# A block tokenizer with a pooling group's 16 members adjacent in memory

**Trace summary.** The page is one execution under the profiler, slowest core; times in us unless marked ns, Lnnn a source line. Parts: engine busy times, 40 slices in busy tenths (PEclk is TensorE's granted clock), DMA queues, the critical chain, the costliest instruction groups (busy, mean ns, idle before and its releaser), DMA issues.

```text
span 632.1 us, 5962 instructions
## 1 busy us (share of the span) xinstructions
PE 506.9 (80%) x1976; PEld 322.8 (51%) x1976; DVE 514.6 (81%) x845; ACT 153.1 (24%) x330; POOL 232.5 (37%) x226
## 2 busy tenths in 40 slices
PE   5999499592605957889699799999996977867977
PEld 5888488481504423476577333232232555546754
DVE  0999999999999999767688577777774299999890
ACT  0023320310401130134400233333332133222221
POOL 1065831903701163017800444444441025145441
PEclk9999899697767897979879999999999566897996
DMA  8964224000008400000100000000000000000000
GB/s 330 418 242 151 115 65 201 1 0 0 0 1 355 181 1 0 1 0 2 33 1 1 0 2 1 0 0 0 0 0 1 0 1 1 1 0 17 10 26 17
DMA packets 7241, 34.35 MB, mean 54 GB/s; under 512 B 1321, under 2 KB 3249, under 8 KB 4401
## 3 DMA queue, kind: packets, MB, share of 16 engines
q1 hardware_dynamic: 5360, 32.05, 12.8%
q10 hardware_dynamic: 1856, 1.99, 0.9%
HBM read 32.99 MB, written 1.05 MB: 54 GB/s over the span
## 4 chain that ended last, share of the span: by engine, by line
DVE 62%; PE 16%; issue 8%; POOL 5%; ACT 5%; DMA 4%; SPq 1%; DVEq 0%; POOLq 0%; ACTq 0%
DVE pooled L864 8%; DVE pooled L854 6%; DVE pooled L848 4%; PE ps L1231 4%; PE ps L1421 4%; DMA arena<-in_x 4%; DVE arena L1068 3%; POOL arena L348 3%; PE ps L1331 3%; DVE bst L780 2%; DVE arena L906 2%; DVE cst L1077 2%; PE ps L1513 2%; ACT arena L659 2%; DVE xn L800 1%
## 5 line engine op out<-in xcount | busy, mean ns | idle before, releaser
L1267 PE MATMUL ps<-arena 128*128 128x256 f32 x512 | 113.1, 383 | 6.4 <-DMA arena<-in_x 6.4
L1267 PEld LDWEIGHTS ps<-arena 128*128 128x128 f32 x512 | 98.5, 193 | 20.1 <-DMA arena<-in_x 6.4
L348 POOL TENSOR_TENSOR arena<-arena,pooled 128x2048 f32<-128x2048 f32 x16 | 72.6, 4576 | 94.3 <-DVE pooled L864 59.5
L1231 PE MATMUL ps<-projw,pooled 128*128 128x256 f32 x96 | 30.5, 491 | 50.8 <-ACT pooled L569 50.8
L1421 PE MATMUL ps<-arena,h0T 128*64 128x512 f32 x256 | 61.0, 598 | 0.4 <-ACT h0T L672 0.4
L864 DVE TENSOR_REDUCE pooled<-arena 128x128 f32<-128x2048 f32 x16 | 57.5, 3659 | 0.0
L587 ACT ACTIVATE arena<-arena 128x2048 f32<-128x2048 f32 x16 | 30.6, 1916 | 96.5 <-POOL arena L348 96.5
L1231 PEld LDWEIGHTS ps<-projw,pooled 128*128 128x128 f32 x96 | 24.2, 257 | 57.0 <-issue 52.3
L854 DVE TENSOR_REDUCE pooled<-arena 128x512 f32<-128x8192 f32 x3 | 43.1, 14373 | 0.0
L848 DVE TENSOR_REDUCE pooled<-arena 128x512 f32<-128x8192 f32 x3 | 42.9, 14290 | 0.0
L1331 PE MATMUL ps<-high,x_high_low 128*128 128x512 f32 x128 | 40.7, 431 | 1.7 <-ACTq L645 0.8
(11 more groups left out here) (188 smaller groups left out, 872.5 us busy)
## 6 DMA issues: line engine op xcount, KB each, us to landing
arena<-in_x SPq DMA_DIRECT2D x15, 1024.0 KB, 10.9
arena<-in_lstm_w SPq DMA_DIRECT2D x1, 4096.0 KB, 22.3
arena<-in_convw SPq DMA_DIRECT2D x3, 1024.0 KB, 13.2
arena<-in_experts SPq DMA_DIRECT2D x1, 2048.0 KB, 7.8
arena<-in_w_gu SPq DMA_DIRECT2D x1, 1408.0 KB, 10.8
arena<-in_convw SPq DMA_DIRECT2D x2, 512.0 KB, 5.2
arena<-in_x SPq DMA_DIRECT2D x2, 512.0 KB, 6.3
attw<-in_attw SPq DMA_DIRECT2D x1, 1024.0 KB, 31.0
```

The source lines that it names most:

```text
L348: pool.tensor_tensor(dev[:, n % 4], xin[:, c % 2, :, cc, r0:r0 + P], bc(mean[:, c % 2, cc * CR + r0:cc * CR + r0 + P].unsqueeze(1), [P, BS ...
L1231: ins = e.matmul(dst, w, x, start=(i == 0), stop=(i == len(pairs) - 1))
L1267: ins = e.matmul(ps[:, 2 * (c % 2) + o, 0:CR], convw[:, k, cc, o * P:(o + 1) * P], xin[:, c % 2, k, cc], start=(k == 0 and cc == 0), stop= ...
```

**Old kernel.**

| | before |
|---|---|
| median time | 634.49 us |
| time of the profiled execution | 633.94 us |
| its span | 632.1 us |
| VectorE busy | 514.6 us (81%) |
| TensorE matmul busy | 506.9 us (80%) |
| GpSimd busy | 232.5 us (37%) |
| ScalarE busy | 153.1 us (24%) |
| convolution matmuls (line 1267), 512 of them | 113.1 us |
| GpSimd's subtraction of the mean (line 348), 16 times | 72.6 us, 4,576 ns each |
| ScalarE's squares (line 587), 16 times | 30.6 us, 1,916 ns each |

**Reference program.**

```python
blocks = x.reshape(B, nb, bs, D)                       # bs = 16, D = 256
conv_out = jnp.einsum('bnkd,odk->bno', blocks, conv_w) + conv_b
mean = blocks.mean(axis=2, keepdims=True)
std_pool = jnp.sqrt(((blocks - mean) ** 2).sum(axis=2) / (bs - 1))
max_pool = blocks.max(axis=2)
combined = jnp.concatenate([conv_out, std_pool, max_pool], axis=-1)
h = combined @ proj_w.T + proj_b                       # then a layer norm and a position table
```

**Patch.** The buffers of `x` and of the deviations are ordered by half, block and member, so that the 16 members of a pooling group are adjacent. The convolution takes every 16th number as its moving operand, a step of 64 bytes. All engines now work by pieces of 128 blocks and one half; the convolution runs through one input half after the other, and a half of a buffer is loaded again when its own readers are done. The special first chunk of VectorE is gone, and the convolution's weights come in four parts by input half.

```diff
-        xin = arena[:, 0:16384].rearrange("p (s k c r) -> p s k c r", s=2, k=BS, c=DC)
+        xin = arena[:, 0:16384].rearrange("p (s c r k) -> p s c r k", s=2, k=BS, c=DC)
...
-        dev = arena[:, 24576:32768].rearrange("p (b k r) -> p b k r", b=4, k=BS)
+        dev = arena[:, 24576:32768].rearrange("p (b r k) -> p b r k", b=4, k=BS)
...
+        def piece(n):
+
+            return n // 4, n // 2 % 2, n % 2 * P
...
+            def load_x(n):
+                c, cc, r0 = piece(n)
+                if c >= 2 and n % 2 == 0:
+                    sp.wait_ge(conv_half, 2 * (c - 2) + cc + 1)
+                    sp.wait_ge(max_ready, n - 6)
+                    sp.wait_ge(dev_ready, n - 6)
+                sp.dma_start(xin[:, c % 2, cc, r0:r0 + P], a["x"][c, cc, r0 // P]).then_inc(x_in[c % 2][n % 4], 16)
+
+            load_x(0)
+            load_convw(0)
+            load_x(1)
+            load_convw(1)
...
                     pool.tensor_tensor(
-                        dev[:, n % 4], xin[:, c % 2, :, cc, r0:r0 + P],
-                        bc(mean[:, c % 2, cc * CR + r0:cc * CR + r0 + P].unsqueeze(1), [P, BS, P]),
+                    dev[:, n % 4], xin[:, c % 2, cc, r0:r0 + P],
+                    bc(mean[:, c % 2, cc * CR + r0:cc * CR + r0 + P].unsqueeze(2), [P, P, BS]),
...
-                link(e.tensor_reduce(s, xin[:, c % 2].rearrange("p k c r -> p (c r) k"), AX_X, ALU.add))
...
+            def sums_maxima(n):
+                c, cc, r0 = piece(n)
+                e.wait_ge(x_in[c % 2][n % 4], 16 * (c // 2 + 1))
+                m, xs = mean[:, c % 2, cc * CR + r0:cc * CR + r0 + P], xin[:, c % 2, cc, r0:r0 + P]
+                links(e.tensor_reduce(m, xs, AX_X, ALU.add), False)
+                if n % 4 == 0 and c >= 2:
                     e.wait_ge(proj_ready, c - 1)
+                e.tensor_reduce(comb[:, c % 2, 4 + cc, r0:r0 + P], xs, AX_X, ALU.max).then_inc(max_ready, 1)
+                e.wait_ge(dve_chain, count[0])
+                e.tensor_scalar(m, m, 1.0 / BS, None, ALU.mult).then_inc(mean_ready, 1)
...
+            for n in range(4 * CH):
+                sums_maxima(n)
+                if n >= 2:
+                    square_sums(n - 2)
+            square_sums(4 * CH - 2)
+            square_sums(4 * CH - 1)
...
+                for cc in range(DC):
+                    e.wait_ge(x_in[c % 2][2 * cc], 16 * (c // 2 + 1))
+                    e.wait_ge(x_in[c % 2][2 * cc + 1], 16 * (c // 2 + 1))
+                    for k in range(BS):
+                        if c == 0 and k % 8 == 0:
+                            e.wait_ge(convw_in[2 * cc + k // 8], 16)
                         for o in range(DC):
                             ins = e.matmul(ps[:, 2 * (c % 2) + o, 0:CR], convw[:, k, cc, o * P:(o + 1) * P],
-                                           xin[:, c % 2, k, cc], start=(k == 0 and cc == 0),
+                                           xin[:, c % 2, cc, :, k], start=(k == 0 and cc == 0),
                                            stop=(k == BS - 1 and cc == DC - 1))
...
+                        if cc == 1 and k == 11 and c >= 1:
+                            tok(c - 1)
+                    ins.then_inc(conv_half, 1)
```

More of the change, by code:

```diff
@@ L148, in program @@
         x_in = [[sem(f"x_in{s}_{q}") for q in range(KQ)] for s in range(2)]
-        first_in = [sem("first_in0"), sem("first_in1")]
-        convw_in = [sem(f"convw_in{q}") for q in range(KQ)]
+        conv_half = sem("conv_half")
+        convw_in = [sem(f"convw_in{q}") for q in range(2 * DC)]
         small_in = sem("small_in")
@@ L161, in program @@
         ident_made = sem("ident_made")
-        conv_ready = sem("conv_ready")
         conv_used = sem("conv_used")
@@ L268, in xq_slot @@
             return 192 + i * 4 * D // BLK
-        def loads(c, q):
-            return c // 2 + 1 - (c % 2 == 0 and q == 0)
+        def piece(n):
+            return n // 4, n // 2 % 2, n % 2 * P
         def bc(ap, shape):
@@ L280, in _, with load_convw @@
         def _(sp):
[L281 to L292, removed]
-            sp.dma_start(attw[:], a["attw"]).then_inc(attw_in, 16)
[L294 to L303, removed]
+            def load_convw(h):
+                cc, k0 = h // 2, h % 2 * 8
+                sp.dma_start(convw[:, k0:k0 + 8, cc], a["convw"][:, cc, k0:k0 + 8]).then_inc(convw_in[h], 16)
+            def load_x(n):
[9 more added lines that the diff above has]
+            load_convw(1)
+            load_x(2)
+            load_convw(2)
+            load_x(3)
+            load_convw(3)
+            for n in range(4, 8):
+                load_x(n)
+            sp.dma_start(attw[:], a["attw"]).then_inc(attw_in, 16)
+            for n in range(8, 16):
+                load_x(n)
+            sp.wait_ge(conv_half, 2 * CH)
+            sp.wait_ge(max_ready, 4 * CH)
             sp.wait_ge(dev_ready, 4 * CH)
@@ L338, in _, with deviations @@
             pool.memset(ones[:], 1.0).then_inc(ones_made, 1)
[L340 to L348, removed]
-                        dev[:, n % 4], xin[:, c % 2, :, cc, r0:r0 + P],
-                        bc(mean[:, c % 2, cc * CR + r0:cc * CR + r0 + P].unsqueeze(1), [P, BS, P]),
[L351 to L355, removed]
+            def deviations(n):
+                c, cc, r0 = piece(n)
+                pool.wait_ge(mean_ready, n + 1)
+                if n >= 4:
+                    pool.wait_ge(ss_ready, n - 3)
+                pool.tensor_tensor(
+                    dev[:, n % 4], xin[:, c % 2, cc, r0:r0 + P],
+                    bc(mean[:, c % 2, cc * CR + r0:cc * CR + r0 + P].unsqueeze(2), [P, P, BS]),
+                    ALU.subtract).then_inc(dev_ready, 1)
+            for n in range(4 * CH):
+                deviations(n)
+                if n == 7:
                     pool.wait_ge(small_in, NSMALL * 16)
@@ L361, in _ @@
             pool.wait_ge(ss_ready, 4 * CH)
-            pool.wait_ge(conv_ready, CH)
+            pool.wait_ge(conv_half, 2 * CH)
             ekz = ek[:, :, :].rearrange("p c (s t) -> p c s t", t=TP)
             ekvz = ekv[:, :, :].rearrange("p c (s t) -> p c s t", t=TP)
-            pool.wait_ge(max_ready, CH)
+            pool.wait_ge(max_ready, 4 * CH)
             pool.memset(arena[:, 12416:8192 + WP * WN], 0.0).then_inc(ffpad_made, 1)
@@ L541, in small @@
                 e.dma_start(dst, src).then_inc(small_in, 16)
-            e.wait_ge(x_in[0][KQ - 1], 16)
+            e.wait_ge(x_in[0][3], 16)
             small(cols[:], a["cols"])
@@ L561, in keep_conv @@
                     e.wait_ge(proj_ready, c - 1)
-                e.wait_ge(conv_ready, c + 1)
+                e.wait_ge(conv_half, 2 * c + 2)
                 for o in range(DC):
@@ L617, in _ @@
                     e.wait_ge(dev_ready, 4 * CH)
-                    e.wait_ge(mean_ready, CH)
+                    e.wait_ge(mean_ready, 4 * CH)
                     for i in range(4):
@@ L842, in tok_rest @@
                 layernorm(xj, hj, j0, GT, xn1_ready)
[L844 to L847, removed]
-                link(e.tensor_reduce(s, xin[:, c % 2].rearrange("p k c r -> p (c r) k"), AX_X, ALU.add))
-                e.tensor_scalar(s, s, 1.0 / BS, None, ALU.mult).then_inc(mean_ready, 1)
-            def maxima(c):
-                if c >= 2:
-                    e.wait_ge(proj_ready, c - 1)
-                e.tensor_reduce(comb[:, c % 2, 4:6].rearrange("p c r -> p (c r)"),
-                                xin[:, c % 2].rearrange("p k c r -> p (c r) k"), AX_X, ALU.max).then_inc(max_ready, 1)
@@ L857, in square_sums @@
[L857 to L892, removed]
+            def sums_maxima(n):
+                c, cc, r0 = piece(n)
+                e.wait_ge(x_in[c % 2][n % 4], 16 * (c // 2 + 1))
+                m, xs = mean[:, c % 2, cc * CR + r0:cc * CR + r0 + P], xin[:, c % 2, cc, r0:r0 + P]
+                links(e.tensor_reduce(m, xs, AX_X, ALU.add), False)
+                if n % 4 == 0 and c >= 2:
+                    e.wait_ge(proj_ready, c - 1)
+                e.tensor_reduce(comb[:, c % 2, 4 + cc, r0:r0 + P], xs, AX_X, ALU.max).then_inc(max_ready, 1)
+                e.wait_ge(dve_chain, count[0])
+                e.tensor_scalar(m, m, 1.0 / BS, None, ALU.mult).then_inc(mean_ready, 1)
@@ new lines, in square_sums @@
+            def square_sums(n):
+                c, cc, r0 = piece(n)
+                if n % 4 == 0 and c >= 2:
+                    e.wait_ge(std_ready, c - 1)
+                e.wait_ge(sq_ready, n + 1)
+                e.tensor_reduce(ss[:, c % 2, cc, r0:r0 + P], dev[:, n % 4], AX_X, ALU.add).then_inc(ss_ready, 1)
+            for n in range(4 * CH):
+                sums_maxima(n)
[3 more added lines that the diff above has]
+            square_sums(4 * CH - 1)
@@ L1237, in tok @@
                 e.wait_ge(conv_used, 2 * c + 2)
-                e.wait_ge(max_ready, c + 1)
+                e.wait_ge(max_ready, 4 * c + 4)
                 e.wait_ge(std_ready, c + 1)
@@ L1570, in gates_by_half @@
```

(4 more changed lines are left out.)

**Effect.** The kernel now needs 7.7% more time.

The changed kernel takes 682.62 us (median of 10 runs, 676.99 to 689.88) against 633.49 us before (10 runs, 627.30 to 639.43): 1.077 times the time, 95% interval 1.072 to 1.083. It is slower by about 49 us. Three of the changed kernel's runs, near 690 us, count as slow, and the ratio leaves such runs out. The profiled execution took 685.83 us, its span is 684.0 us (632.1 before).

A forecast was written before the change was run, and what follows sets the result against it. The prediction took VectorE to bound the stage: 16 pieces at 7.2 us make 115 us, with a start near 6 us and 3 us at the end, near 124 us. The rest follows 67 us earlier: 570 us, range 558 to 665.

The forecast's parts named there:

- VectorE bound the kernel before, and adjacent members make its reductions shorter: VectorE's reductions set the pace from 14.67 to 191.07 us; over adjacent members, 2,048 numbers would take 2.33 us, not 3.58.
- the unhindered case: Convolution matmuls stay at 0.21 us, 512 in 109 us, TensorE ending near 130 us; kernel 570 us, chance 0.60 of faster.
- The named way to a slower kernel: Each convolution column costs TensorE 1.75 ns, 229 us in all; kernel about 678 us; chance 0.35 of slower by over 1%.
- The middle case: VectorE's ratio, 1.75 to 1.07, applied to TensorE's 512 convolution matmuls: 179 us for them and about 625 us for the kernel.
- The term for the unhindered stage: VectorE's first stage starts near 6 us, works 115 us, adds about 3 us and ends near 124 us.
- the 67 us of gain: With VectorE's stage ending near 124 us, the rest of the kernel was to follow 67 us earlier.

**Why the prediction was wrong.**

The main cause: the moving operand's step of 64 bytes makes each convolution matmul take 0.431 us instead of 0.21 us. The 512 of them are busy 221.5 us instead of 113.1, and TensorE, not VectorE, ends the stage. With the reads made adjacent and all else of the change kept, the kernel took 588.7 us; with the step alone put into the kernel before, 683.8 us, the time of the whole change (682.6 us).

- **VectorE bound the kernel before, and adjacent members make its reductions shorter: right.** VectorE was busy for 176.2 of the 176.4 us from 14.67 to 191.07 us, though the chain of waits is not its alone there. The forecast was 2.33 us for a reduction of 2,048 numbers, worked out from two later reductions over adjacent members (886 ns for 704, 680 ns for 512). Measured: 2.28 us, where the same three reductions over stepped members had taken about 3.6 us for as many numbers. VectorE's busy time in the whole kernel fell from 514.6 to 449.4 us.
- **"I hold the unhindered case for the likeliest": the step that failed.** The unhindered case is a TensorE that the new step costs nothing: the prediction left it at 0.21 us a matmul, 109 us for 512, though it said itself that no row showed what a step of 64 bytes costs TensorE. The rows did show what a step costs another engine that reads the same memory: VectorE's numbers went from 1.07 to 1.75 ns. The measured cost on TensorE is 0.431 us for 256 columns, 1.68 ns a column, within 4% of VectorE's 1.75 ns. With the reads made adjacent it went back to 0.211 us. TensorE had no reserve for it: the convolution would have to end near 130 us to stay beside VectorE, and it ended at 248 us.
- **The named way to a slower kernel was what happened.** It took 1.75 ns a column, 448 ns a matmul and 229 us in all, let the mixing, the next stage, start near 256 us and gave 678 us. Measured: 0.431 us, 221.5 us, 263.87 us and 682.6 us. The matmuls were a little cheaper; the start at 11.46 us, four projections in TensorE's way (three of 5.18 us and the last of 8.39) and the first layer norm were dearer, 42 us up to the mixing instead of 27. The two errors offset each other in part, so that 678 us lies as near as it does is partly luck. It stood outside the range, whose upper end was 665 us: a range that is to hold a rival has to reach the rival's own time.
- **The middle case (VectorE's ratio of 1.75 to 1.07 applied to 0.21 us, 625 us) did not come.** The ratio on TensorE is 2.0, not 1.6. The cost of a stepped number in nanoseconds was nearly the same on both engines; the ratio was not. Whether that is more than chance no run shows: VectorE read at steps of 512 and 2,048 bytes, TensorE at 64.
- **The term for the unhindered stage was too small as well.** The forecast let VectorE end near 124 us: a start at 6 us, 115 us of work and 3 us at the end. With the reads made adjacent its last sum of squares ended near 142 us: the start came at 5.6 us and its work took 107.9 us, but in between it waited 28.6 us, 22.6 of them for squares, 4.2 for projections and 1.8 for loads. 21.24 us of the wait for squares came while ScalarE's queue issued small loads, from 22.13 to 39.23 us, ahead of its first square; no run moved those loads. So the mixing started at 162.5 us, about 17 us later than the 67 us of gain that were forecast would put it, and the kernel took 588.7 us, not 570. The few us that are left lie in the rest of the kernel, whose length varied between 413.8 and 426.4 us from trace to trace.

**What to carry to other kernels.**

A layout that makes one engine's reads adjacent has to be priced for every reader: before a shared buffer is turned, put the new step into the other readers alone, as a kernel of its own, and look at the pace of their instructions. Where TensorE reads float32 columns as its moving operand, the loss came between a step of 8 bytes, with two columns in each 16 bytes, and a step of 16: at 8 bytes a matmul was 5% longer than with adjacent columns, at 16 or 64 bytes more than twice as long. And where an engine made faster reaches its next helper earlier, look at what that helper's queue does at that time.

**What the runs showed of the hardware.**

- **The step's cost on TensorE is a jump between 8 and 16 bytes, and it doesn't grow up to 64.** A float32 matmul of 128x256 took 0.211 us with adjacent columns, 0.222 us at 8 bytes, 0.451 us at 16 bytes and 0.431 us at 64 bytes, all at a granted clock of 1.00. Other types, other sizes and steps between 8 and 16 bytes were not tried.
- **The slower kernel had the higher clock in this stage.** In the changed kernel the granted clock was 1.00 from the start to 240 us, while in the kernel before TensorE waited now and then and was granted 0.75 to 0.95, as means of 20 us each, from 60 to 160 us. The higher clock in the changed kernel is thus no sign of more work done.
- **GpSimd gained too.** Its subtraction of the mean from 2,048 numbers went from 4,576 to 3,685 ns; with the new layout the mean is the same number for 16 neighbours, where before it was a new one for each. The change moved both operands at once, so which of them made it faster stays open.
